# Transposing DMAs in place of TensorE transposes in an attention and mixture-of-experts layer on eight cores

**Trace summary.** How to read it: one execution, slowest core, us unless ns; L and a number is a source line. 1 busy time by engine, 2 the same in 40 slices (tenths; PEclk the granted TensorE clock), 3 DMA queues, 4 the chain that set the end, 5 groups by cost and what they waited for, 6 DMA issues and landing times.

```text
span 4315.0 us, 77283 instructions; the slowest of 8 cores (4252.7 to 4315.0 us)
## 1 busy us (share of the span) xinstructions
PE 4108.4 (95%) x31066; PEld 2338.0 (54%) x31066; DVE 752.7 (17%) x1595; ACT 2474.7 (57%) x2036; POOL 362.1 (8%) x426
## 2 busy tenths in 40 slices
PE   5999999999999999999999999798999998999988
PEld 2444445666666666666666666444444443444433
DVE  1433664000000000000000000244110000000025
ACT  2332003999999999999999999333101121222212
POOL 0000000000000000000000000000202222222221
PEclk9999999999999999999999999999999999999999
DMA  8995215954564454433332332443655466555178
GB/s 207 254 263 175 84 53 153 141 93 84 102 122 74 73 84 63 109 78 70 78 73 55 65 64 55 167 176 149 209 170 167 135 202 195 169 166 161 44 208 309
DMA packets 245321, 571.97 MB, mean 133 GB/s; under 512 B 154224, under 2 KB 183024, under 8 KB 217712
## 3 DMA queue, kind: packets, MB, share of 16 engines
q0 software_dynamic: 65744, 297.43, 31.2%
q1 hardware_dynamic: 167712, 194.10, 14.5%
q10 hardware_dynamic: 11520, 75.50, 5.5%
HBM read 937.32 MB, written 242.48 MB: 273 GB/s over the span
## 4 chain that ended last, share of the span: by engine, by line
PE 85%; DMA 7%; ACT 3%; issue 2%; DVE 2%; POOL 0%; another core or an unknown queue 0%; ACTq 0%; DVEq 0%; POOLq 0%; SPq 0%
PE pS L362 23%; PE pS L371 21%; PE pS L326 10%; PE pS L502 10%; PE pS L519 6%; PE pS L322 5%; DMA wsl<-wsp,widx 4%; PE pS L417 3%; PE pS L451 3%; PE pS L460 3%; ACT p_expS L607 1%; DMA p_wv<-wv 1%; PE pS L551 1%; DMA x1b<-x_sp 1%; DMA out<-x1b 1%
## 5 line engine op out<-in xcount | busy, mean ns | idle before, releaser
L607 ACT ACTIVATE p_expS<-pS,cexpb 128x1536 bf16<-128x1536 f32 x1366 | 1963.1, 1589 | 88.2 <-PE pS L362 83.7
L371 PEld LDWEIGHTS pS<-vtb,p_expS 128*128 128x128 bf16 x8192 | 523.1, 98 | 175.0 <-issue 17.4
L371 PEld LDWEIGHTS pS<-p_vtb,p_expS 128*128 128x128 bf16 x8192 | 521.1, 97 | 177.9 <-issue 21.0
L371 PE MATMUL pS<-p_vtb,p_expS 128*128 128x129 bf16 x8192 | 582.6, 220 | 9.9 <-issue 9.3
L371 PE MATMUL pS<-vtb,p_expS 128*128 128x129 bf16 x8192 | 583.9, 220 | 6.5 <-issue 5.9
L362 PE MATMUL pS<-qtb,ktb 128*128 128x512 bf16 x2048 | 553.8, 378 | 10.6 <-issue 5.4
L502 PE MATMUL pS<-wsl,hbk 128*128 128x512 bf16 x2496 | 553.5, 380 | 9.4 <-DMA wsl<-wsp,widx 8.0
L362 PE MATMUL pS<-qtb,p_ktb 128*128 128x512 bf16 x2048 | 552.8, 378 | 6.3 <-issue 2.6
L502 PEld LDWEIGHTS pS<-wsl,hbk 128*128 128x128 bf16 x2496 | 242.5, 98 | 297.8 <-issue 14.4
L738 DVE COPY p_avc<-pS 128x264 f32<-128x264 f32 x64 | 27.7, 433 | 1860.6 <-PE pS L371 1860.6
L519 PE MATMUL pS<-wsl,acb 128*128 128x512 bf16 x1248 | 296.9, 393 | 37.2 <-DMA wsl<-wsp,widx 37.2
(11 more groups left out here) (123 smaller groups left out, 2299.6 us busy)
## 6 DMA issues: line engine op xcount, KB each, us to landing
wsp<-wall POOLq DMA_DIRECT2D x48, 2048.0 KB, 16.4
p_xs<-xT ACTq DMA_DIRECT2D x64, 1024.0 KB, 11.0
hs_sp<-p_zt POOLq DMA_DIRECT2D x39, 512.0 KB, 6.6
eo_sp<-eo SPq DMA_DIRECT2D x39, 512.0 KB, 2.6
p_xb<-xmine SPq DMA_DIRECT2D x16, 1024.0 KB, 6.0
x_sp<-p_xb SPq DMA_DIRECT2D x16, 1024.0 KB, 3.8
x1b<-x_sp SPq DMA_DIRECT2D x16, 1024.0 KB, 15.6
out<-x1b SPq DMA_DIRECT2D x16, 1024.0 KB, 9.0
```

The lines of the kernel that those rows point to most:

```text
L371: return pe.matmul(av_acc(s), expS[c // 3 % 3][:, c % 3 * 512 + s * 128: c % 3 * 512 + (s + 1) * 128], vtb[u // 16 % 2][:, k * VW: k * VW ...
L607: ac.activation(expS[G % 3][:, 0:w], pS[:, G % 2 * 1536: G % 2 * 1536 + w], AF.Exp, bias=cexpb[:], scale=float(HD ** -0.5)).then_inc(ac_ex ...
```

**Starting point.**

| | before |
|---|---|
| three runs, us | 4312.56, 4832.05, 4304.23; median 4312.56 |
| profiled execution, us | 4316.56; span of its slowest core (core 6) 4315.0 |
| spans of the eight cores, us | 4252.7 to 4315.0 |
| PE / ACT / DVE / POOL busy | 95% / 57% / 17% / 8% |
| PE, DMA share: output projection, 2755 to 3010 us | PE busy 238.88 of 255 us, granted clock 1.00, DMA 0.45, 172 GB/s |
| PE, DMA share: experts, 3290 to 4095 us | PE busy 764.91 of 805 us, granted clock 0.98, DMA 0.50, 155 GB/s |
| PE, DMA share: tail, 4095 to 4315 us | PE busy 186.44 of 220 us, granted clock 0.93, DMA 0.81, 256 GB/s |

**Computes.**

```python
q, k, v = x @ Wq, x @ Wk, x @ Wv                  # x [2, 8192, 2048]; 16 heads, 4 KV heads, 128 wide
q, k = rope(q), rope(k)
a = softmax(q @ k.T / sqrt(128)) @ v              # not causal
x1 = layernorm(x + a @ Wo)
h = rmsnorm(x1) * rms_weight
p = softmax(h @ router_w)                         # 8 experts, the two largest, rescaled to sum 1
moe = sum_e p_e * ((silu(h @ w_gate[e]) * (h @ w_up[e])) @ w_down[e])     # 2048 -> 1024 -> 2048
sh = (silu(h @ sw_gate) * (h @ sw_up)) @ sw_down
out = layernorm(x1 + moe + sh)
```

**Patch.** The barrier (`end_phase`) is removed. SyncE loads the attention tiles with transposing DMAs straight into `atT` (four buffers, the first four issued in attention's last three units), and after storing a tile of `h` reads it back with a transposing DMA into `hT`. The TensorE transposes and ScalarE evictions of both are removed. The residual tiles of the projection's start (`xb`) are loaded during attention's last eight units. The scatters of tokens are spread over shared units 7 to 22. The down weights are laid out in two halves of the contraction, not of the output columns, so that slot 4 falls free when the first halves of all four products are done. The shared down weights are converted to bf16 during attention, and the tail has six `x1b` buffers, two filled during the expert stage.

```diff
+    swdb = spill("swdb", [2 * 128, 8192], BF16)
-    atn = [al(f"atn{i}", (128, 2048), BF16) for i in range(2)]
-    atT = [al(f"atT{i}", (128, NH * 128), BF16) for i in range(2)]
+    atT = [al(f"atT{i}", (128, NH * 128), BF16) for i in range(4)]
...
-        def end_phase(e, k):
-            e.drain().then_inc(phase_end, 1)
-            e.wait_ge(phase_end, 5 * k)
...
             def wo_half(n, hf):
                 if hf == 0:
-                    pe.wait_ge(ac_at, 2 * n + 2)
+                    pe.wait_ge(d_atT[n % 4], 16 * (n // 4 + 1))
...
             def logits(n):
-                pe.wait_ge(ac_ht, 2 * n + 2)
+                pe.wait_ge(d_hT[n % 2], 16 * (n // 2 + 1))
...
             def shared_unit(u):
+                if u < 4:
+                    for i in range(2):
+                        pe.wait_ge(d_hT[i], 16 * (2 * u + 2))
...
-            att_transpose(0, 0)
-            att_transpose(0, 1)
+            pe.wait_ge(ve_cp, 2 * NU)
             for n in range(NMY):
-                if n + 1 < NMY:
-                    att_transpose(n + 1, 0)
                 wo_half(n, 0)
-                if n + 1 < NMY:
-                    att_transpose(n + 1, 1)
                 wo_half(n, 1)
-                if n >= 1:
-                    h_transpose(n - 1)
                 if n >= 2:
                     logits(n - 2)
+            shared_unit(0)
             logits(NMY - 2)
-            shared_unit(0)
             shared_unit(1)
-            h_transpose(NMY - 1)
-            pe.wait_ge(ac_ht, 2 * NMY)
             shared_unit(2)
             logits(NMY - 1)
...
             def down(b, q, hf):
-                if hf == 0 and q % 2 == 0:
-                    pe.wait_ge(d_w[4 + q // 2], 16 * (b + 1))
+                if q == 0:
+                    pe.wait_ge(d_w[4 + hf], 16 * (b + 1))
                 for i in range(4 * hf, 4 * hf + 4):
                     mm = pe.matmul(DB[q][:], acb[b % 2][:, i * 128:(i + 1) * 128],
-                                   wsl[4 + q // 2][:, i * 1024 + (q % 2) * 512: i * 1024 + (q % 2) * 512 + 512],
+                                   wsl[4 + hf][:, i % 4 * 2048 + q * 512: i % 4 * 2048 + (q + 1) * 512],
                                    start=(i == 0), stop=(i == NFC - 1))
                 if hf == 1:
                     mm.then_inc(pe_bd, 1)
+                elif q == 3:
+                    mm.then_inc(pe_bh, 1)
...
         # SyncE, attention and the output projection
+            def load_atT(n):
+                if n >= 4:
+                    sp.wait_ge(pe_wo, 2 * (n - 4) + 2)
+                sp.dma_start(out=atT[n % 4][:].rearrange("p (i t) -> p i t", t=128),
+                             in_=at_sp[n * 128:(n + 1) * 128, :], transpose=True).then_inc(d_atT[n % 4], 16)
             for u in range(NU):
                 if u:
                     store_att(u - 1)
+                if u == 56:
+                    sp.wait_ge(pe_av, 48 * NCH)
+                    sp.dma_start(out=rwb[:], in_=rw.partition_broadcast(128)).then_inc(d_rwb, 16)
+                    for n in range(3):
+                        load_xb(n)
...
+                if u == NU - 3:
+                    for i in range(3):
+                        sp.wait_ge(d_at[i], 16 * (21 if i == 0 else 20))
+                    for n in range(4):
+                        load_atT(n)
             store_att(NU - 1)
...
             for n in range(NMY):
+                if n + 4 < NMY:
+                    load_atT(n + 4)
                 sp.wait_ge(ac_x1, n + 1)
                 sp.dma_start(out=x1_sp[n * 128:(n + 1) * 128, :], in_=xb[n % 3][:]).then_inc(d_x1s[n % 3], 16)
                 sp.wait_ge(ve_h, n + 1)
                 sp.dma_start(out=h_sp[n * 128:(n + 1) * 128, :], in_=hb[n % 2][:]).then_inc(d_hs[n % 2], 16)
                 if n + 3 < NMY:
                     load_xb(n + 3)
+                sp.wait_ge(d_hs[n % 2], 16 * (n // 2 + 1))
+                if n >= 2:
+                    sp.wait_ge(d_hT[n % 2], 16 * (n // 2))
+                sp.dma_start(out=hT[:].rearrange("p (j t) -> p j t", t=2048)[:, :, n * 128:(n + 1) * 128],
+                             in_=h_sp[n * 128:(n + 1) * 128, :], transpose=True).then_inc(d_hT[n % 2], 16)
...
+            load_x1(0)
+            load_x1(1)
             for b in range(NB):
...
             sp.wait_ge(pe_bu, 2 * NB)
-            for n in range(4):
-                sp.dma_start(out=x1b[n][:], in_=x1_sp[n * 128:(n + 1) * 128, :]).then_inc(d_x1b[n], 16)
+            for n in range(2, 6):
+                load_x1(n)
...
         # GpSimd
+                elif u <= 24:
+                    i = u // 4 - 5
+                    po.dma_start(out=swdb[i * 128:(i + 1) * 128, :].rearrange("p (a x) -> p a x", x=2048),
+                                 in_=swd[i * 128:(i + 1) * 128, :].rearrange("p (a x) -> p a x", x=2048)
+                                 ).then_inc(d_cd, 16)
...
             for n in range(NMY):
+                po.wait_ge(pe_u, 7 + n)
                 po.wait_ge(d_hsc[n % 4], 16 * (n // 4 + 1))
...
                     if k < 4:
                         po.wait_ge(pe_bg if k % 2 == 0 else pe_bu, 2 * (b - 1) + k // 2 + 1)
+                    elif k == 4:
+                        po.wait_ge(pe_bh, b)
                     else:
-                        po.wait_ge(pe_bd, 4 * (b - 1) + 2 * (k - 3))
+                        po.wait_ge(pe_bd, 4 * b)
```

More of the change, by code:

```diff
@@ L207, in build_nc @@
           for i in range(2)]
-    x1b = [nc.alloc_sbuf_tensor_at(f"x1b{i}", [128, 2048], F32,
-                                   offset=(WO3 + 2 * 16384 if i < 2 else hT_OFF) + (i % 2) * 8192)
-           for i in range(4)]
+    x1b = [nc.alloc_sbuf_tensor_at(f"x1b{i}", [128, 2048], F32, offset=o) for i, o in enumerate(
+        (P3_OFF + 57344, TOP64 + 49152, WO3 + 32768, WO3 + 40960, hT_OFF, hT_OFF + 8192))]
     ea = [nc.alloc_sbuf_tensor_at(f"ea{i}", [128, 2048], BF16, offset=hT_OFF + 16384 + i * 4096)
@@ L215, in build_nc @@
             for i in range(4)]
-    al = mkalloc("p5", start=TOP64 + 32768 + 16384)
+    al = mkalloc("p5", start=TOP64 + 57344, limit=TOP64 + 60416)
     dg = [al(f"dg{i}", (128, 128), BF16) for i in range(4)]
@@ L254, in sem @@
             return stack.enter_context(nc.semaphore(name))
-        phase_end = sem("phase_end")
         d_id = sem("d_id"); ve_init = sem("ve_init")
@@ L273, in build_nc @@
         d_wo = sem("d_wo"); d_rt = sem("d_rt"); po_z = sem("po_z")
-        d_cs = sem("d_cs")
+        d_cs = sem("d_cs"); d_cd = sem("d_cd")
         d_cv = [sem(f"d_cv{i}") for i in range(2)]
@@ L277, in build_nc @@
         d_rwb = sem("d_rwb")
-        d_atn = [sem(f"d_atn{i}") for i in range(2)]
-        pe_at = sem("pe_at"); ac_at = sem("ac_at")
+        d_atT = [sem(f"d_atT{i}") for i in range(4)]
+        d_hT = [sem(f"d_hT{i}") for i in range(2)]
         d_xb = [sem(f"d_xb{i}") for i in range(3)]
@@ L284, in build_nc @@
         ac_st = sem("ac_st"); ve_st = sem("ve_st"); ac_x1 = sem("ac_x1"); ve_h = sem("ve_h")
-        pe_t = sem("pe_t"); ac_ht = sem("ac_ht"); pe_lg = sem("pe_lg")
+        pe_lg = sem("pe_lg")
         d_sw = [sem(f"d_sw{i}") for i in range(4)]
@@ L293, in build_nc @@
         pe_bg = sem("pe_bg"); pe_bu = sem("pe_bu"); ac_bs = sem("ac_bs"); ve_ba = sem("ve_ba")
-        pe_ba = sem("pe_ba"); ac_ba = sem("ac_ba")
+        pe_bh = sem("pe_bh"); pe_ba = sem("pe_ba"); ac_ba = sem("ac_ba")
         pe_bd = sem("pe_bd"); ac_bd = sem("ac_bd")
@@ L299, in build_nc @@
         d_eb = [sem(f"d_eb{i}") for i in range(4)]
-        d_x1b = [sem(f"d_x1b{i}") for i in range(4)]
-        d_out = [sem(f"d_out{i}") for i in range(4)]
+        d_x1b = [sem(f"d_x1b{i}") for i in range(6)]
+        d_out = [sem(f"d_out{i}") for i in range(6)]
         pe_z = sem("pe_z"); ve_z = sem("ve_z"); ve_bn5 = sem("ve_bn5"); ve_mv5 = sem("ve_mv5")
         ac_s5 = sem("ac_s5"); ve_s5 = sem("ve_s5"); ac_o = sem("ac_o"); ve_dg = sem("ve_dg")
-        def end_phase(e, k):
-            e.drain().then_inc(phase_end, 1)
-            e.wait_ge(phase_end, 5 * k)
         def tensor_program(pe):
@@ L416, in wo_half @@
                     for i in range(NH):
-                        mm = pe.matmul(pA[:, q * 512:(q + 1) * 512], atT[n % 2][:, i * 128:(i + 1) * 128],
+                        mm = pe.matmul(pA[:, q * 512:(q + 1) * 512], atT[n % 4][:, i * 128:(i + 1) * 128],
                                        wo_sb[:, i * 2048 + q * 512: i * 2048 + (q + 1) * 512],
@@ L552, in tensor_program @@
                                   act_sh[:, i * 2048 + n * 128: i * 2048 + (n + 1) * 128],
-                                  wsl[q // 2][:, i * 1024 + (q % 2) * 512: i * 1024 + (q % 2) * 512 + 512],
+                                  wsl[i // 4][:, i % 4 * 2048 + q * 512: i % 4 * 2048 + (q + 1) * 512],
                                   start=(i == 0), stop=False)
@@ L608, in scalar_program @@
                               bias=cexpb[:], scale=float(HD ** -0.5)).then_inc(ac_exp, 1)
```

(56 more changed lines are left out.)

**Outcome.** Change in run time: -2.3%.

The changed kernel took 4207.75 us (median of ten runs) against 4312.77 us before (ten runs), about 105 us less. The ratio is 0.9766, with a 95% interval of 0.9731 to 0.9802: the kernel is clearly faster, and by over 2% by the best estimate, but the interval just reaches past 0.98.

A forecast was written before the change was run, and what follows sets the result against it. The prediction took TensorE (95% busy) to bound the kernel. Its terms, 22 + 36 + 9 + 15 + 10 = 92 us, taken from 4312.6 us gave about 4221 us, range 4180 to 4275.

The forecast's parts named there:

- The gap after attention: Between attention's last matmuls and the output projection's first: loading the first four transposed tiles during attention saves about 22 us.
- The projection: Output projection: without TensorE transposes a tile falls from 17.27 to 15.0 us, SyncE's queue sometimes limiting; 36 us saved.
- The rival: contention: Output projection: two contended transposing loads set a tile at 22 us, about 4336 us; beyond 4400 at 26 us (0.05).
- Shared units: Behind the projection's last tile: the wait for its transposes and their evictions goes, about 9 us.
- Experts: Expert stage: down weights' second half needed 1.7 us later, earlier issue helping little; about 15 us over seven expert changes.
- Tail: Kernel's end: the 14.2 us shared-down-weight wait goes, eo store and gather remain; with earlier residual loads 10 us.

**Why the prediction was right, and which terms were mis-sized.**

The kernel became faster by 105 us (4312.8 to 4207.8 us, ratio 0.9766), where 92 us were forecast. The main cause is that TensorE no longer transposes in the output projection, nor waits for the evictions of what it transposed: with the transposes and their evictions alone put back into the changed kernel, it took 4259.7 us against 4204.8, the projection rose from 226.0 to 270.9 us and the shared units behind it from 223.9 to 236.3 us. That is 57 of the 114 us that the median core's span lost. The saving that each term named came, but two terms, projection and experts, were 9 us too small each: in the projection the charge for SyncE's queue did not come, and in the experts the slow matmuls behind the waits had been left out. The forecast put 0.52 and 0.43 on the two sides of 2%, and the interval, 0.9731 to 0.9802, still touches that line: on which side the kernel lies is not settled by these runs.

**The gap after attention: forecast 22 us, measured 20.3.** The step said that loading the first tiles during attention takes store, barrier, load and first transposes out of the gap between attention's last matmuls and the projection's first. It went from 21.8 to 1.5 us. With the loads alone moved back behind attention's last store it was 10.2 us; with the transposes alone back, 5.6 us. So of the 20.3 us, waiting for the last store and a load behind it is worth 8.7 and the first transposes with their evictions 4.1; the remaining 7.5 us were not tried apart. They hold the barrier itself and the longer load: 12.2 us before, beside residual rows and weights, against 4.6 us with the loads moved back alone. Behind such a gap TensorE also runs slow: with the loads moved back the granted clock was 0.61 over the gap and 0.80 over the next 13 us, that is partly at 1.2 and partly at 2.4 GHz, which cost the projection 2.2 us.

**The projection: forecast 36 us, measured 45.3. This is the first mis-sized term.** The prediction put a tile at 15.0 us, on the ground that one turn of SyncE's loop (two transposing loads, three short issues, a wait for stores) would at times exceed the 14.2 us of the matmuls. The turns did become long, longer than the 12 to 13 us that were counted: a load into `hT` held the queue for 4.8 us in the median, not 3.3, the loads into `hT` were issued from 2737.6 to 2952.6 us, 14.3 us a turn, and a turn in the middle took 15.5 us (changed kernel, SyncE's queue: start, issue time):

```profile
2854.66 4.33 SPq L979 DMA_TRANSPOSE hT<-h_sp  x1
2859.09 2.44 SPq L941 DMA_TRANSPOSE p_atT<-at_sp  x1
...
2870.18 4.15 SPq L979 DMA_TRANSPOSE hT<-h_sp  x1
```

SyncE fell behind tile by tile, yet by little over 2 us in all: `hT`'s load was issued 12.2 us after the first tile's end and 14.6 us after the last's. Four buffers of attention tiles, three of residual rows, and logits two tiles late absorb that, and no TensorE wait for `atT` or `hT` is left in the profile. A tile is 14.2 us, and the 0.8 us a tile that the forecast charged for the queue are 13 us that did not come (a tile before took 17.0 us on average and not 17.27, which takes some 4 us off the gain again). A queue's turn that is a little longer than the tile delays nothing for as many tiles as the buffers cover; to be charged, it has to outrun them.

**What the 45 us consist of.** The prediction took the 3.1 us a tile, from 17.27 to 14.2, as one sum. Adding 32 transposes per tile that nobody reads or waits for lengthened the stage by 27.2 us, 53 ns each: TensorE's own work. Most of the other 18 us are hand-offs: within the stage TensorE waited 16.1 us before, in 14 of the 16 tiles (15.8 us with the transposes put back), for ScalarE's eviction of the next attention tile, which stood in ScalarE's order behind the normalisation and the eviction of `hT`. Another 1.4 us are the slow first matmuls behind the long gap (8.36 us for 32, against 6.92 us later). ScalarE was busy for only 57% of the span and still held TensorE up in nearly each tile.

**The rival: contention.** The strongest way to the other side was that two transposing loads per tile would take 22 us beside the other traffic. They landed in medians of 6.1 us (attention tiles) and 7.2 us (`hT`), and DMA's busy share rose from 0.45 to 0.80. There was room, but not much; how much more the stage would have borne was not tried. The longest landing that the rival went by, 32.5 us, stood in the expert stage, beside the gathers of weights. (The rival's "beyond 4400" for 26 us a tile is by its own sum about 4396 us.) The Trainium skill, page "Advanced Engine Details and Errata", section "X-Bar Transpose (TRN2)", states that transposing DMAs are as fast as regular ones. For the attention tiles the trace agrees: the plain 512 KB load landed in 6.7 us before, the transposing one in 6.1 us after. For `h` it does not quite: in the same stage its 512 KB store landed in 5.2 us and the transposing load of the same rows in 7.4 us.

**Shared units: forecast 9 us, measured 12.1.** Two waits for ScalarE's evictions of the last tiles (7.6 and 1.7 us) and the slow restart of matmuls behind them went: the first 16 matmuls took 6.09 us before and 3.61 us after. The stage is 223.9 us on every core.

**Experts: forecast 15 us, measured 24.2. This is the second mis-sized term.** The step named the right part of the change, the new layout of the down weights. Three measurements bear on it: putting the old layout back into the changed kernel cost 27 us; the new layout alone in the kernel before gave 26 us (ratio 0.9934, 0.9882 to 0.9985); and the stage itself lies anywhere from 851 to 866 us from one kernel to another with the same expert code. The layout does two things at once: the second half is needed 8 matmuls later, and the slot of the first half falls free 8 matmuls (1.7 us) earlier. The forecast counted on the first and held the second, the earlier issue, to help little; they were not tried apart, so that part of the step is not shown. What the sum left out is the clock. At one change of expert before, TensorE waited 2.72, 1.44 and 3.01 us within 13 us, and the 24 matmuls that followed took 8.29 us; undelayed ones take 5.34 us. The kernel before, engine PE in order of time, and the changed kernel at such a place:

```profile
3561.02 3.61 PE L502 MATMUL pS<-wsl,hbk 128*128 128x512 bf16 x16 [2.72 <-DMA wsl<-wsp,widx]
3566.07 1.89 PE L519 MATMUL pS<-wsl,acb 128*128 128x512 bf16 x8 [1.44 <-DMA wsl<-wsp,widx]
3567.79 0.39 PE L509 MATMUL pS<-sid_b,an 128*128 128x128 bf16 x4
3571.19 8.29 PE L519 MATMUL pS<-wsl,acb 128*128 128x512 bf16 x24 [3.01 <-DMA wsl<-wsp,widx]
```

```profile
3476.04 1.89 PE L485 MATMUL pS<-wsl,acb 128*128 128x512 bf16 x8
3480.56 3.61 PE L485 MATMUL pS<-wsl,acb 128*128 128x512 bf16 x16 [2.64 <-DMA wsl<-wsp,widx]
```

The granted clock was 0.77 from 3565 to 3580 us before, and 1.00 from 3474 to 3485 us after. Over the expert stage of core 6 the matmuls of the down product fell from 296.9 to 287.7 us of busy time at the same count (mean 393 to 383 ns), 9 us of its 23, beside 11 us less of waits (45.2 to 34.5 us). The Trainium skill, page "TensorE: Matmul & The Clock Gate", section "HAM oscillation — how this bites in real kernels", describes this: a wait for DMA between bursts lets the clock fall and the next burst starts slow, each time anew. The trace agrees at the place before, where the 24 matmuls lost 3 us behind their wait, but not at every wait: the 16 matmuls behind the 2.64 us of the changed kernel ran at full clock.

**Tail: forecast 10 us, measured 9.4.** Here the sum is right and its parts partly trade, so its closeness is in part luck. The wait for the shared down weights (14.2 us) went, but the wait for the gathered expert rows grew from 4.7 to 13.0 us, because it is the chain of the last store and the gathers that opens the tail. The store's landing fell from 13.8 to 4.7 us on core 6, the gathers rose from 11.3 to 13.2 us. From then on the chain after the change is matmuls, 8.63 us a tile, to the end, where before it ran through the loads and stores of the residual rows (kernel before, chain of waits):

```profile
4261.17 15.08 DMA out<-x1b
4276.31 12.61 DMA x1b<-x_sp
```

```profile
4168.02 6.91 PE pS L519 x32
4176.65 6.91 PE pS L519 x32
```

(The second is the changed kernel.) Which of the tail's three parts, six buffers, two early loads, or half the weights' bytes, gave it was not tried.

**What to carry to other kernels.**

Moving transposes from a saturated TensorE to DMA gave back their own time (27.2 us for 512, 53 ns each) and, on top, 16 us of waiting for an eviction that another engine did late in its program order: follow the chain round one loop iteration, and price the hand-off as well as the work. An issuing queue whose turn is slightly longer than the loop need not cost anything (here 2.4 us of lag over 16 tiles cost nothing), so count lag times iterations against the buffers before charging it. Load the first tiles of a stage from the stage before (20.3 us here, with the barrier and the first transposes), and count for a removed wait of TensorE also the slow matmuls behind it.

**What the runs showed of the hardware that was not expected.**

- With fewer waits the mean granted clock of the eight cores rose from between 0.986 and 0.990 to between 0.994 and 0.997. The lower level followed waits of a few us that came close together: 2.72, 1.44 and 3.01 us within 13 us in the expert stage were followed by 24 matmuls in 8.29 us in place of 5.34, while one wait of 2.64 us was followed by 16 matmuls in 3.61 us, at full clock.
- The kernel with the old down layout and the rest of the change took longer in the expert stage (893.2 us) than the kernel before (880.9 us) with the same layout. One execution each, with a variation of some 8 us either way, cannot tell whether the rest of the change costs something there; that stays open.
